# Longer use of the gathered kv rows, q gathers ahead of kv gathers, and an unrolled counting loop in a graph kernel

**Profile.** How to read it: one execution, slowest core, us unless ns; L and a number is a source line. 1 busy time by engine, 2 the same in 40 slices (tenths; PEclk the granted TensorE clock), 3 DMA queues, 4 the chain that set the end, 5 groups by cost and what they waited for, 6 DMA issues and landing times. The chain is left out here.

```text
span 6044.8 us, 50172 instructions
## 1 busy us (share of the span) xinstructions
PE 2936.2 (49%) x13052; PEld 2259.2 (37%) x13052; DVE 3948.6 (65%) x6514; ACT 1424.4 (24%) x2575; POOL 3372.8 (56%) x3333
## 2 busy tenths in 40 slices
PE   7513100000000000167888485787777878774777
PEld 5412100000000000045555332666666666664456
DVE  7367777884455454465333353999999999995763
ACT  1123323331333333111222100222222222221220
POOL 0367767777777777543302234777777777773100
PEclk9655555555555555577999787888888888886888
DMA  3033353332353333332322223999999999994114
GB/s 95 34 95 109 114 163 108 105 105 77 115 209 107 114 106 111 93 122 81 98 63 80 69 97 129 295 300 299 301 299 301 298 301 299 300 300 142 50 52 146
DMA packets 286005, 948.92 MB, mean 157 GB/s; under 512 B 78224, under 2 KB 118807, under 8 KB 244308
## 3 DMA queue, kind: packets, MB, share of 16 engines
q0 software_dynamic: 167376, 470.76, 26.9%
q1 hardware_dynamic: 118484, 476.59, 23.8%
HBM read 626.03 MB, written 332.84 MB: 159 GB/s over the span
## 5 line engine op out<-in xcount | busy, mean ns | idle before, releaser
L1240 PE MATMUL e_psE<-e_we,e_eaT 128*128 128x256 f32 x3136 | 933.2, 425 | 358.2 <-ACT e_eaT L1182 187.0
L1098 POOL DMA_INDIRECT e_kv<-kv,rec x784 | 902.5, 1151 | 358.7 <-issue 209.3
L765 POOL DMA_INDIRECT g_g<-t,rec x784 | 778.2, 993 | 279.7 <-issue 279.4
L765 POOL DMA_INDIRECT g_g<-t,dst_of x784 | 743.1, 948 | 259.7 <-issue 257.6
L1240 PEld LDWEIGHTS e_psE<-e_we,e_eaT 128*128 128x128 f32 x3136 | 666.7, 216 | 484.8 <-ACT e_eaT L1182 197.0
L1398 PE MATMUL j_psM<-ident,tail 128*128 128x128 f32 x32 | 7.2, 415 | 1149.5 <-PEq L53 1149.5
L1241 PE MATMUL e_psE<-e_kv,ident 128*128 128x256 f32 x1568 | 514.0, 412 | 0.0
L802 DVE TENSOR_TENSOR_SCAN g_wv<-g_fx,g_wv 128x2176 f32<-128x2176 f32 x98 | 459.0, 4683 | 0.4 <-issue 0.4
L1105 POOL DMA_INDIRECT e_q<-q,q_of x392 | 381.0, 972 | 119.4 <-issue 119.4
L1398 PEld LDWEIGHTS j_psM<-ident,tail 128*128 128x128 f32 x32 | 6.7, 321 | 1150.2 <-issue 1150.2
L942 ACT ACTIVATE g_st<-g_wv 128x2048 f32<-128x2048 f32 x98 | 375.9, 3835 | 0.0
(11 more groups left out here) (512 smaller groups left out, 6633.8 us busy)
## 6 DMA issues: line engine op xcount, KB each, us to landing
state<-e_st SPq DMA_DIRECT2D x98, 1088.0 KB, 6.1
e_ea<-in_edge_attr SPq DMA_DIRECT2D x98, 896.0 KB, 9.4
state_f<-g_st SPq DMA_DIRECT2D x49, 1088.0 KB, 4.3
state_b<-g_st SPq DMA_DIRECT2D x49, 1088.0 KB, 4.3
m_work<-xs SPq DMA_DIRECT2D x119, 128.0 KB, 2.2
ys<-m_work SPq DMA_DIRECT2D x119, 128.0 KB, 1.7
xs<-g_ta SPq DMA_DIRECT2D x28, 512.0 KB
g_g<-t,rec POOLq DMA_INDIRECT x784
```

What stands on the lines that cost most here:

```text
L765: pool.indirect_dma_start(g[:, u, j, :], None, tab, bass.IndirectOffsetOnAxis(ap=at_, axis=0)).then_inc(gat[u], 16)
L1098: pool.indirect_dma_start(kv[:, u, b, :], None, c.kv, bass.IndirectOffsetOnAxis(ap=c.rec[:, t, 1:2], axis=0)).then_inc(gkv[u][b // 4], 16)
L1240: nc.tensor.matmul(half, eaT[:, m, j, k, :], we[:, k, :], start=(k == 0), stop=False)
```

**Old kernel.**

| | before |
|---|---|
| time, median of 3 runs (lowest to highest) | 6044.77 us (6044.45 to 6045.44) |
| profiled execution, time | 6046.48 us |
| profiled execution, span from first to last instruction | 6044.8 us |
| mean granted TensorE clock | 0.725 |
| VectorE (DVE) busy in the span | 3948.6 us (65%) |
| GpSimd (POOL) busy in the span | 3372.8 us (56%) |
| TensorE (PE) busy in the span | 2936.2 us (49%) |
| between 4400 and 5000 us (edge pass): VectorE, GpSimd, TensorE busy | 546.22, 444.28, 476.00 us |
| same stretch: granted clock, DMA share, rate | 0.88, 0.96, 300 GB/s |

**Task.**

```python
q = (x @ Wq + bq).reshape(n, H, C)          # n = 6250, H = 8, C = 32
k = (x @ Wk + bk).reshape(n, H, C)
v = (x @ Wv + bv).reshape(n, H, C)
e = (edge_attr @ We).reshape(-1, H, C)      # 100000 x 256
k_j = k[src] + e
v_j = v[src] + e
q_i = q[dst]
alpha = jnp.sum(q_i * k_j, axis=-1) / jnp.sqrt(jnp.float32(C))
amax = jax.ops.segment_max(alpha, dst, num_segments=n)
ex = jnp.exp(alpha - amax[dst])
denom = jax.ops.segment_sum(ex, dst, num_segments=n)
alpha = ex / denom[dst]
out = jax.ops.segment_sum(v_j * alpha[:, :, None], dst, num_segments=n)
out = out.reshape(n, HC) + x @ Ws + bs
```

**Patch.** Three things change. In the edge pass VectorE adds the attributes' part to the values in place, in kv, where it wrote the sum to wv; the weighing then reads kv and writes wv, and `used` is raised by the weighing and no longer after the sums. GpSimd issues a block's four q gathers, behind their wait on `q_used`, ahead of its eight kv gathers, behind their wait on `used`. In the graph passes TensorE's counting loop is written out in full: 98 blocks of eight matmuls, with waits on constants instead of a loop counter.

```diff
--- before.py
+++ after.py
@@ -945,12 +945,11 @@
         @block.tensor
         def _(pe):
             nc.tensor.matmul(spare[0][:, 0:LO], c.zrow[:, 0:P], c.zrow[:, 0:LO], start=True, stop=False)
-            with pe.Fori(0, NBLK // U) as i:
-                for u in range(U):
-                    pe.wait_ge(made, i * U + u + 1)
-                    for j in range(B):
-                        last = nc.tensor.matmul(spare[0][:, 0:LO], oh[:, u, :, j], ol[:, u, :, j], start=False, stop=False)
-                    last.then_inc(taken, 1)
+            for n in range(NBLK):
+                pe.wait_ge(made, n + 1)
+                for j in range(B):
+                    last = nc.tensor.matmul(spare[0][:, 0:LO], oh[:, n % U, :, j], ol[:, n % U, :, j], start=False, stop=False)
+                last.then_inc(taken, 1)
             nc.tensor.matmul(spare[0][:, 0:LO], c.zrow[:, 0:P], c.zrow[:, 0:LO], start=False, stop=True).then_inc(hd, 1)
             pe.wait_ge(hc, 1)
             nc.tensor.matmul(spare[1][:, 0:1], c.triT[:], tot[:], start=True, stop=True).then_inc(off, 1)
@@ -1091,19 +1090,19 @@
             for blk in range(NBLK):
                 u = blk % U
                 if blk >= U:
+                    pool.wait_ge(q_used, blk - U + 1)
+                    c.alone(pool)
+                for m in range(B // 2):
+                    t = blk * B + 2 * m
+                    pool.indirect_dma_start(q[:, u, m, :], None, pairs, bass.IndirectOffsetOnAxis(
+                        ap=c.q_of[:, t:t + 1], axis=0)).then_inc(gq[u], 16)
+                if blk >= U:
                     pool.wait_ge(used, blk - U + 1)
                     c.alone(pool)
                 for b in range(B):
                     t = blk * B + b
                     pool.indirect_dma_start(kv[:, u, b, :], None, c.kv, bass.IndirectOffsetOnAxis(
                         ap=c.rec[:, t, 1:2], axis=0)).then_inc(gkv[u][b // 4], 16)
-                if blk >= U:
-                    pool.wait_ge(q_used, blk - U + 1)
-                    c.alone(pool)
-                for m in range(B // 2):
-                    t = blk * B + 2 * m
-                    pool.indirect_dma_start(q[:, u, m, :], None, pairs, bass.IndirectOffsetOnAxis(
-                        ap=c.q_of[:, t:t + 1], axis=0)).then_inc(gq[u], 16)
 
         @block.vector
         def _(v):
@@ -1135,9 +1134,8 @@
                         v4 = kv[:, u, 4 * half:4 * half + 4, D:2 * D]
                         v.wait_ge(ep, blk * 4 + 2 * half + 2)
                         tt(q4, quad, q4, ALU.mult)
-                        tt(wv[:, 4 * half:4 * half + 4, :], v4, quad.rearrange("p (j n) -> p j n", j=4), ALU.add).then_inc(ed, 2)
+                        tt(v4, v4, quad.rearrange("p (j n) -> p j n", j=4), ALU.add).then_inc(ed, 2)
                     v.drain()
-                    v.sem_inc(used, 1)
                     nc.vector.tensor_reduce(at[:, :, 1:B1].rearrange("p h b -> p b h"),
                                             q[:, u, :, :].rearrange("p m (j h k) -> p (m j) h k", j=2, k=C), AX.X,
                                             ALU.add).then_inc(q_used, 1)
@@ -1152,9 +1150,10 @@
                     v.drain()
                     tt(ex[:], at[:], top[:], ALU.subtract).then_inc(exd, 1)
                     v.wait_ge(cwd, blk + 1)
-                    weighed = wv[:].rearrange("p b (h k) -> p b h k", k=C)
-                    tt(weighed, weighed, cw[:, :, 1:B1].rearrange("p h b -> p b h").unsqueeze(3).to_broadcast([P, B, H, C]),
-                       ALU.mult)
+                    tt(wv[:].rearrange("p b (h k) -> p b h k", k=C),
+                       kv[:, u, :, D:2 * D].rearrange("p b (h k) -> p b h k", k=C),
+                       cw[:, :, 1:B1].rearrange("p h b -> p b h").unsqueeze(3).to_broadcast([P, B, H, C]),
+                       ALU.mult).then_inc(used, 1)
                     tt(by_head(before[:]), by_head(st[:, 1 - u, B - 1, 0:D]), of_head(0), ALU.mult)
                     v.drain()
                     tt(cw[:, :, 0], cw[:, :, 0], den[:, :, B], ALU.mult)
```

**Effect.** Slower: a run takes 3.7% more time than it did.

The changed kernel took 6264.38 us (median of 8 runs, 6254.58 to 6269.97), the kernel before 6044.61 us beside it. The ratio is 1.0366, 95% interval 1.0354 to 1.0377: slower by 219.8 us.

A forecast was written before the change was run, and what follows sets the result against it. The prediction took VectorE to set the pace in the edge pass: 0 us per block, 0 us for the unrolled loop, 2 us won at the start, 6044.8 − 2 = 6043 us; 8 times in 10 between 6034 and 6092.

The forecast's parts named there:

- VectorE set the pace before, and its work stays the same: Edge pass: VectorE runs 98 blocks of about 17.7 us, almost nothing awaited; its operations, shapes and number are kept.
- the unrolled loop is off the path: Graph pass: TensorE's count loop touches a VectorE wait of 10.0 us in all; unrolling it was put at 0 us.
- the last kv gather of a block would be out 17.4 us after the end of the reduction: Edge pass, GpSimd: reduction ends at 4193.8, last kv gather out at about 4211.2 instead of 4203.6.
- landing in 6.4 us: Edge pass: a block's last kv gather lands 6.4 us after about 4211.2, so it is there at 4217.6.
- half a block of TensorE's work behind it, put at about 3 us: Edge pass: TensorE's last twelve matmuls end at 4220.6, VectorE wants them at 4224.5; about 4 us left, 0 us per block.
- The other side: Edge pass: kv landing in 10 to 11 us, TensorE's clock lower; VectorE waits 0.5 to 1 us per block, 6110 us; slower 0.33.
- the start of the pass: Edge pass start: q no longer comes last, so the first products can begin about 2 us sooner.

**Why the prediction was wrong.**

The forecast was 6043 us, no change, and the kernel became 219.8 us slower (6044.61 to 6264.38 us).

**The cause.** Issuing the four q gathers of a block ahead of its eight kv gathers makes the first kv rows late. With this order alone the kernel took 6262.81 us, ratio 1.0366, as the whole change did. TensorE waits for the first four kv gathers before it begins a block's sums. The third and fourth of them now go out beside or behind SyncE's state store (1088 KB) and attribute load (1 MB), and the fourth landed in 9.9 us in the blocks read from the trace, against 6.7 us at the median for the first four before. With the attribute load cut to an eighth, and the order as changed, the time was 6055.64 us, 12 us above the kernel before: the late landing is what turns the order into a loss. The same cut changed nothing in the kernel before (ratio 1.0007, 0.9997 to 1.0017). With only one q gather ahead, which brings the fourth kv gather out before the store and also 4 us sooner, it was 6061.38 us against 6047.56 us.

**Right: VectorE set the pace before, and its work stays the same.** VectorE's busy time went from 3948.6 to 3956.0 us, and the weighing takes 2.29 us from either tile.

**Right: the unrolled loop is off the path.** Alone it gave a ratio of 0.9992 (0.9982 to 1.0001).

**Right: the last kv gather of a block would be out 17.4 us after the end of the reduction.** In the blocks read it started at 4309.60 us and took 0.94 us, which ends 17.4 us after the reduction's end at 4293.19. One gather of a block is still stretched; it was the fourth kv gather (2.32 us) and is now the second q gather. It lies beside VectorE's weighing, an operation with two inputs in SBUF of 2.29 us, and takes 2.49 us instead of 0.95. The Trainium skill, page "SBUF — State Buffer", section "SBUF: two separate sides", says that a VectorE operation with two SBUF inputs and a GpSimd instruction reading SBUF exclude each other at a shared port pair; by that rule, the trace agrees for the weighing (2.49 against 0.95 us). It doesn't show it for the shorter accumulations, which read two SBUF tiles too: the q gather beside them took 0.94 us.

**Wrong in size: landing in 6.4 us.** That was one median over all eight places in a block. The last gather, to which the prediction applied it, landed in 7.6 us. The fourth, which TensorE waits for, landed in 9.9 us now that it goes out where the store and the attribute load run. A landing time belongs to a place in the block's timetable and not to a transfer. The Trainium skill, page "DMA: Bandwidth & Descriptors", section "Queues, rings and completion order", says that each DMA engine takes turns, packet by packet, among the queues that have work; the trace agrees in that kv gathers of GpSimd's queue took 9.9 us beside SyncE's load and 5.3 us just before it.

**The step that failed: the prediction followed the last kv gather, with half a block of TensorE's work behind it, put at about 3 us.** It had these rows there at 4217.6 us, the sums ready at 4220.6 us, and VectorE wanting them at 4224.5 us, so that about 4 us seemed left. TensorE waits for the first four gathers and then needs the whole block behind them, and this path is the longer one. Two errors stand in the term. The half block was counted by the matmuls of the source; in the records one fp32 matmul shows as two (1568 records for the 784 products with the keys), so half a block is 24 records and about 5.2 us at the full clock, and a block is 10.4 us. That error alone would not have changed the forecast: 4217.6 + 5.2 = 4222.8 us is still ahead of 4224.5 us. The path did. On the prediction's own time axis the fourth gather goes out 11.4 us after the reduction's end at 4193.8, TensorE starts 10.1 us after that, and takes 12.3 us for the block: 4227.6 us, 3.1 us too late. The 12.3 us hold the first four matmuls after TensorE's idle time, which take 1.86 to 2.05 us instead of 1.03 us, at the lower of the clock's two levels (1.2 of 2.4 GHz; the granted clock was 0.53 from 4314.8 to 4317 us). That is no effect of the change, as a block of the kernel before took 12.7 us with the same slow start.

Both misses are needed for the loss. With 6.4 us in place of the 10.1 us the same path ends at 4223.9 us, in time, and so it went with the small attribute load, where TensorE started 6.1 us after the fourth gather and the kernel took 6055.64 us. TensorE's part itself was changed in no run; its share is read from the traces.

Put together with the measured terms, the chain from one reduction to the one two blocks later is 0.8 us to the first q gather, 6.6 us for the four q gathers, 4.0 us to the fourth kv gather, 10.1 us until TensorE starts, 12.3 us of TensorE and 4.7 us of VectorE: 38.6 us in the blocks read, against 35.5 us that VectorE's own work takes in two blocks. Over the whole pass two blocks took 40.0 us on the mean against 35.5 us before, 2.3 us a block. VectorE's waits rose by 221.0 us, nearly the whole of the 223.2 us by which the span grew.

**The other side was named and priced too low.** The prediction told of gathers landing in 10 to 11 us beside store and load with TensorE at the lower clock, and gave 0.5 to 1 us a block, 6110 us. The late landing is the one that happened; the price was a third of the true one, and the prediction's only figure for TensorE's work behind the gathers is the 3 us for half a block.

**Wrong in sign: the start of the pass.** About 2 us were to be won; VectorE's waits in the first block went from 21.4 us to 3.1 + 20.6 = 23.7 us, and the first block's weighing began at 3793.57 us instead of 3787.53, of which 1.2 us are the whole pass beginning later. Why the rest is lost wasn't tried apart from the others.

**The longer use of kv isn't free, but small.** Alone it took 6061.33 us, ratio 1.0030 (1.0018 to 1.0041); VectorE then waits 20.5 us for TensorE. In the whole change this part adds nothing that can be seen: the order alone costs as much as the whole.

**What to carry to other kernels.**

When a load is moved within a block, follow its chain through every consumer to the point where its buffer is free again, beginning with the first piece that anyone waits for, and hold it against the blocks that the buffers cover. Take the landing time from the place in the timetable where the load will be issued, not the median over all. Where two gathers compete for the same place, as q and kv did here, the one with the longer work behind it goes first: the first kv rows had 12.3 us of TensorE behind them. Rows that are needed only in the middle of a block can land as late as 10.8 us after issue at little cost, as the run with only the longer use of kv shows (18 us in all).

**What the runs showed of the hardware.**

Gathers of the same 2 KB rows landed in 5.3 us at the median just ahead of a 1 MB store and a 1 MB load of another queue and in 9.9 us beside them. With the load cut to an eighth and the store left whole, the time from the issue of the fourth such gather to TensorE's start fell from 10.1 to 6.1 us. DMA engines 96% busy at 300 GB/s were no bound for the kernel before: with 247 GB/s of traffic it took the same time (ratio 1.0007).
